# One stage for the normalisation behind attention and the last layer, with squares and sums on ScalarE

### What does this kernel compute?

```python
def _layernorm(x, axis=-1, eps=1e-05):
    m = jnp.mean(x, axis=axis, keepdims=True)
    v = jnp.var(x, axis=axis, keepdims=True)
    return (x - m) / jnp.sqrt(v + eps)
...
    x = _layernorm(x + _L1_gnn_ref(x, edge_index), axis=-1)
    x = _layernorm(x + _L2_gnn_ref(x, edge_index, edge_type_4, ...), axis=-1)
    x = _layernorm(x + _L3_gnn_ref(x, edge_attr_128, edge_index, W1, b1, W2, b2), axis=-1)
...
# the last layer
        agg = jax.ops.segment_sum(edge_attr, receivers, num_segments=x.shape[0])
        node_inputs = jnp.concatenate([x, agg], axis=-1)
        h = jax.nn.relu(node_inputs @ W1 + b1)
        x_new = h @ W2 + b2
```

### Which lines change?

The two last stages become one. The weights of the last layer are loaded in the stage before. A normalisation is split into `centre` (VectorE), `square_sums` (ScalarE: squares with an accumulated sum per tile, then the root with scale and bias) and `scale_to` (VectorE). At the scan's end and in the new stage the groups are staggered: VectorE centres a later group while ScalarE squares an earlier one. In the new stage the second normalisation of a group runs one group behind, the first two groups ahead; `scale_to` writes `X` straight from `RES`, and `b2` is added for five tiles at once.

```diff
+
+        def centre(s, dve, g, A, st, centred):
+            a = A[:, cols(g), :]
+            s.link(dve.tensor_reduce(st[:, g, 0, :], a, AX.X, ALU.add))
+            s.link(dve.tensor_scalar(st[:, g, 0, :], st[:, g, 0, :], 1.0 / D, None, ALU.mult))
+            s.link(dve.tensor_tensor(a, a, wide(st[:, g, 0, :]), ALU.subtract))
+            dve.sem_inc(centred, 1)
+
+        def square_sums(act, g, A, squared, st, small, centred, summed_up, std_out, turn):
+            act.wait_ge(centred, turn + 1)
+            for k in range(G):
+                a = act.activation(squared[:, k, :], A[:, g * G + k, :], ACT.Square, accum_out=st[:, g, 1, k:k + 1])
+            a.then_inc(summed_up, 1)
+            act.wait_ge(summed_up, turn + 1)
+            act.activation(st[:, g, 2, :], st[:, g, 1, :], ACT.Sqrt, scale=1.0 / D, bias=small[:, 0:1]).then_inc(std_out, 1)
+
+        def scale_to(s, dve, g, out, A, st, std_out, turn):
+            dve.wait_ge(std_out, turn + 1)
+            s.link(dve.reciprocal(st[:, g, 3, :], st[:, g, 2, :]))
+            s.link(dve.tensor_tensor(out[:, cols(g), :], A[:, cols(g), :], wide(st[:, g, 3, :]), ALU.mult))
...
                         act.wait_ge(roots_in, 3)
                         act.activation(V["th"], V["z"], ACT.Tanh).then_inc(roots_out, 1)
                         for g in range(NGRP):
-                            roots(act, st, std_in, std_out, g)
+                            square_sums(act, g, X, sq, st, small, centred, summed_up, std_out, g)
...
                         s.need(s.n)
+                        s.link(dve.memset(small[:], LN_EPS))
+                        centre(s, dve, 0, X, st, centred)
                         for g in range(NGRP):
-                            normalise(s, dve, g, X, sq, st, std_in, std_out, g)
+                            if g + 1 < NGRP:
+                                centre(s, dve, g + 1, X, st, centred)
+                            scale_to(s, dve, g, X, X, st, std_out, g)
...
+        Wa = sb("Wa", [P, 2, D])
+        Wb = sb("Wb", [P, D])
+        b1 = sb("b1", [P, 1])
+        b2 = sb("b2", [P, D])
         next_stage()
...
+            last_weights = sem("last_weights", ctx)
...
                     clear_last_stage(sp)
+                    sp.dma_start(Wa[:], W1m.rearrange("(a i) o -> i a o", a=2)).then_inc(last_weights, 16)
+                    sp.dma_start(Wb[:], W2m).then_inc(last_weights, 16)
+                    sp.dma_start(b1[:], b1m.rearrange("(d o) -> d o", o=1)).then_inc(last_weights, 16)
+                    sp.dma_start(b2[:], b2m.rearrange("(o d) -> o d", o=1).to_broadcast([P, D])).then_inc(last_weights, 16)
                     with beyond_cap(sp):
...
         next_stage()
         with ExitStack() as c1:
-            sq = sb("sq", [P, G, D], F32, c1)
-            st = sb("st", [P, 4, G], F32, c1)
-            own, std_in, std_out = (sem(n, c1) for n in ("own", "std_in", "std_out"))
-            with nc.Block() as block:
-                @block.sync
-                def _(sp):
-                    clear_last_stage(sp)
-
-                @block.scalar
-                def _(act):
-                    for g in range(NGRP):
-                        roots(act, st, std_in, std_out, g)
-
-                @block.vector
-                def _(dve):
-                    s = Steps(dve, own)
-                    for g in range(NGRP):
-                        normalise(s, dve, g, RES, sq, st, std_in, std_out, g)
-                        s.link(dve.tensor_copy(X[:, cols(g), :], RES[:, cols(g), :]))
-
-
-        next_stage()
-        with ExitStack() as c1:
-            Wa = sb("Wa", [P, 2, D], F32, c1)
-            Wb = sb("Wb", [P, D], F32, c1)
-            b1 = sb("b1", [P, 1], F32, c1)
-            b2 = sb("b2", [P, D], F32, c1)
             inT = [sb(f"inT{i}", [P, 2 * D], F32, c1) for i in range(2)]
             hT = [sb(f"hT{i}", [P, D], F32, c1) for i in range(2)]
-            sq = sb("sq", [P, G, D], F32, c1)
-            st = sb("st", [P, 4, G], F32, c1)
+            sq = [sb(f"sq{i}", [P, G, D], F32, c1) for i in range(2)]
+            st = [sb(f"st{i}", [P, NGRP, 4, G], F32, c1) for i in range(2)]
+            small = sb("small_term", [P, 1], F32, c1)
             in_ps = psum("in_ps", [P, 2, 512], c1)
             h_ps = psum("h_ps", [P, 2, 512], c1)
             y_ps = psum("y_ps", [P, 2, 512], c1)
-            loaded, own, turned, kept, hidden, active, outed, taken, std_in, std_out, normed = (
-                sem(n, c1) for n in ("loaded", "own", "turned", "kept", "hidden", "active", "outed", "taken", "std_in",
-                                     "std_out", "normed"))
+            own, turned, kept, hidden, active, outed, taken, ready, normed = (
+                sem(n, c1) for n in ("own", "turned", "kept", "hidden", "active", "outed", "taken", "ready", "normed"))
+            centred, summed_up, std_out = ([sem(f"{n}{i}", c1) for i in range(2)] for n in ("centred", "summed_up", "std_out"))
             out_stored = gather_sem("out_stored")
             with nc.Block() as block:
                 @block.sync
                 def _(sp):
                     clear_last_stage(sp)
-                    sp.dma_start(Wa[:], W1m.rearrange("(a i) o -> i a o", a=2)).then_inc(loaded, 16)
-                    sp.dma_start(Wb[:], W2m).then_inc(loaded, 16)
-                    sp.dma_start(b1[:], b1m.rearrange("(d o) -> d o", o=1)).then_inc(loaded, 16)
-                    sp.dma_start(b2[:], b2m.rearrange("(o d) -> o d", o=1).to_broadcast([P, D])).then_inc(loaded, 16)
 
                 @block.tensor
                 def _(pe):
                     def turn(t):
+                        if t % G == 0:
+                            pe.wait_ge(ready, t // G + 1)
                         pe.transpose(in_ps[:, t % 2, 0:D], X[:, t, :], ident[:])
                         pe.transpose(in_ps[:, t % 2, D:2 * D], ATT[:, t, :], ident[:]).then_inc(turned, 1)
 
@@ -2487,7 +2493,7 @@
                             pe.wait_ge(taken, t - 1)
                         pe.matmul(y_ps[:, t % 2, 0:D], hT[t % 2][:], Wb[:], start=True, stop=True).then_inc(outed, 1)
 
-                    pe.wait_ge(loaded, 64)
+                    pe.wait_ge(last_weights, 64)
                     turn(0)
                     for t in range(NTILE):
                         if t + 1 < NTILE:
@@ -2503,29 +2509,57 @@
                         act.wait_ge(turned, t + 1)
                         act.activation(inT[t % 2][:], in_ps[:, t % 2, 0:2 * D], ACT.Copy).then_inc(kept, 1)
 
-                    act.wait_ge(loaded, 64)
+                    def squares(i, g):
+                        square_sums(act, g, RES, sq[i], st[i], small, centred[i], summed_up[i], std_out[i], g)
+
+                    act.wait_ge(last_weights, 64)
+                    squares(0, 0)
+                    squares(0, 1)
                     keep_turned(0)
                     for t in range(NTILE):
+                        g, k = t // G, t % G
                         if t + 1 < NTILE:
                             keep_turned(t + 1)
                         act.wait_ge(hidden, t + 1)
                         act.activation(hT[t % 2][:], h_ps[:, t % 2, 0:D], ACT.Relu, bias=b1[:, 0:1]).then_inc(active, 1)
-                        if t >= G and t % G == 0:
-                            roots(act, st, std_in, std_out, t // G - 1)
-                    roots(act, st, std_in, std_out, NGRP - 1)
+                        if k == 0 and g + 2 < NGRP:
+                            squares(0, g + 2)
+                        if k == 2 and g:
+                            squares(1, g - 1)
+                    squares(1, NGRP - 1)
 
                 @block.vector
                 def _(dve):
                     s = Steps(dve, own)
-                    dve.wait_ge(loaded, 64)
+                    s.link(dve.memset(small[:], LN_EPS))
+                    dve.wait_ge(last_weights, 64)
+
+                    def features(g):
+                        scale_to(s, dve, g, X, RES, st[0], std_out[0], g)
+                        dve.sem_inc(ready, 1)
+                        s.link(dve.tensor_tensor(RES[:, cols(g), :], X[:, cols(g), :],
+                                                 b2[:].unsqueeze(1).to_broadcast([P, G, D]), ALU.add))
+
+                    def last_norm(g):
+                        scale_to(s, dve, g, RES, RES, st[1], std_out[1], g)
+                        dve.sem_inc(normed, 1)
+
+                    centre(s, dve, 0, RES, st[0], centred[0])
+                    centre(s, dve, 1, RES, st[0], centred[0])
+                    features(0)
                     for g in range(NGRP):
+                        if g + 1 < NGRP:
+                            features(g + 1)
+                        if g + 2 < NGRP:
+                            centre(s, dve, g + 2, RES, st[0], centred[0])
                         for t in range(g * G, g * G + G):
```

(7 more changed lines are left out.)

### What did one profiled run look like?

One profiled execution on the slowest core, in us unless ns is written; L12 is line 12 of the kernel. 1 busy time (PEld: TensorE's weight loads), 2 busy tenths in 40 slices (PEclk: granted clock), 3 DMA queues, 4 the chain that ended last, 5 costly groups with the idle time before them and its releaser, 6 DMA issues. The chain is left out here.

```text
span 2630.5 us, 25900 instructions
## 1 busy us (share of the span) xinstructions
PE 868.8 (33%) x4761; PEld 519.1 (20%) x4761; DVE 1722.9 (65%) x5884; ACT 596.5 (23%) x2043; POOL 1306.0 (50%) x1361
## 2 busy tenths in 40 slices
PE   1207887798920010111111320600012322232235
PEld 0103333465510010111111320300001211111114
DVE  7888889654631465656568788635566665666565
ACT  1332323100000344434345421111111111111002
POOL 2004111155025777777777510367577576776703
PEclk9857888899965555555555675855556666666667
DMA  1001121254522333333445630334445456554720
GB/s 41 0 9 64 63 77 63 80 201 141 188 49 48 86 82 81 88 89 89 89 86 93 117 92 0 125 106 117 102 124 165 136 149 127 179 162 131 137 68 25
DMA packets 212912, 254.56 MB, mean 97 GB/s; under 512 B 86865, under 2 KB 172184, under 8 KB 212748
## 3 DMA queue, kind: packets, MB, share of 16 engines
q0 software_dynamic: 45808, 85.38, 16.6%
q1 hardware_dynamic: 141372, 128.19, 16.1%
q10 hardware_dynamic: 25568, 39.33, 4.0%
HBM read 180.81 MB, written 72.01 MB: 96 GB/s over the span
## 5 line engine op out<-in xcount | busy, mean ns | idle before, releaser
L1429 POOL DMA_INDIRECT rank_rows<-m_tab,half_slots x492 | 533.4, 1084 | 234.8 <-issue 172.8
L1274 POOL DMA_INDIRECT pair<-t_tab,slot x492 | 508.6, 1034 | 236.0 <-issue 144.8
L747 PE MATMUL sum_ps<-split,adj 128*128 128x384 bf16 x1875 | 344.2, 349 | 24.4 <-issue 12.3
L1296 PE MATMUL acc<-wrow,ident 128*128 128x512 f32 x192 | 143.1, 837 | 621.8 <-DVEq L2275 621.8
L1443 PE MATMUL acc<-attr_rows,hot 128*32 128x128 f32 x1000 | 129.1, 369 | 633.4 <-ACT hot L1452 630.9
L1511 DVE TENSOR_TENSOR dot_prod<-rank_rows,X 128x640 f32<-128x640 f32 (+1 forms) x108 | 76.5, 762 | 261.7 <-DMA rank_rows<-m_tab,half_slots 230.5
L1443 PEld LDWEIGHTS acc<-attr_rows,hot 128*32 128x32 f32 x1000 | 106.8, 150 | 655.6 <-ACT hot L1452 637.2
L1465 ACT ACTIVATE dot_prod<-dot_prod 128x128 f32<-128x128 f32 x492 | 144.3, 294 | 382.5 <-DVE dot_prod L1511 382.5
L747 PEld LDWEIGHTS sum_ps<-split,adj 128*128 128x128 bf16 x1875 | 195.9, 105 | 169.8 <-issue 62.6
L1004 DVE TENSOR_SCALAR key_hot<-iota_k,edge_col 128x275 bf16<-128x275 f16 x600 | 181.9, 304 | 0.0
L1474 ACT ACTIVATE O<-O,ab 128x128 f32<-128x128 f32 x492 | 147.5, 387 | 117.8 <-DVEq L1594 117.8
(11 more groups left out here) (377 smaller groups left out, 2190.1 us busy)
## 6 DMA issues: line engine op xcount, KB each, us to landing
adj<-adj_tab SPq DMA_DIRECT2D x42, 800.0 KB, 4.3
attr_rows<-in_edge_attr_dram SPq DMA_DIRECT2D x100, 320.0 KB, 4.1
kept_rows<-keep ACTq DMA_DIRECT2D x50, 640.0 KB
kept<-kept_rows SPq DMA_DIRECT2D x48, 640.0 KB, 4.2
adj_tab<-adj SPq DMA_DIRECT2D x25, 800.0 KB, 3.5
rank_rows<-m_tab,half_slots POOLq DMA_INDIRECT x492, 2.8
pair<-t_tab,slot POOLq DMA_INDIRECT x492
kept_scores<-small ACTq DMA_DIRECT2D x50, 40.0 KB
```

Of the source, the lines that this page charges most:

```text
L747: mm = pe.matmul(out, lhs[:, h, :], split[:, h].rearrange("p a d -> p (a d)"), start=h == 0, stop=h == NTILE - 1)
L1274: pool.indirect_dma_start(rows[q][:, k, :], None, table, bass.IndirectOffsetOnAxis(ap=slot[q][:, k:k + 1], axis=0)).then_inc(rows_in[q], 16)
L1296: pe.matmul(acc[:, 0:4 * P].rearrange("p (k d) -> p k d", k=4), ident[:], rows[:, 0:4, 0:D], start=start, stop=False, skip_group_check=True)
L1429: pool.indirect_dma_start(rows[q][:, k, :], None, m_tab, bass.IndirectOffsetOnAxis(ap=slot[q // 2][:, k // G, at_k:at_k + 1], axis=0)).the ...
```

### How fast was the old version?

| | us |
|---|---|
| median of three runs | 2634.71 |
| the profiled execution | 2632.28 |
| its span | 2630.5 |
| VectorE busy | 1722.9 (65%) |
| ScalarE busy | 596.5 (23%) |
| TensorE busy | 868.8 (33%) |
| GpSimd busy | 1306.0 (50%) |

### What happened to the run time?

Change in run time: -0.69%.

The changed kernel takes 2617.61 us (median, 2615.39 to 2618.40) beside 2635.59 us for the kernel before (2632.91 to 2637.52): 18.0 us less, a ratio of 0.9931 with a 95% interval of 0.9914 to 0.9948, four runs of each. The forecast was 2617.5 us.

The account below looks back on a forecast made before the run. The prediction took VectorE to set the pace in the changed stages, with interlocked orders limiting the last one. Gains of 8 us (scan's end) and 11 us (last stage) less 2 us made 17 us: 2617.5 us, range 2609 to 2626.

Parts of the forecast that it names:

- 8 us forecast: Scan's end: the normalisation was to take 17.5 to 18.5 us in place of about 26 us, 8 us gained.
- two of six large VectorE steps: Scan's end: square and sum of each group move from VectorE to ScalarE, out of six large VectorE steps.
- The 3.0 us left for a group: Scan's end: VectorE keeps about 3.0 us a group, slightly more than ScalarE's 2.7 us, so staggering hides ScalarE.
- The interlock: Last stage: ScalarE, after a group's first tile, waits for VectorE to centre the group two ahead, reached after about 6.9 us.
- only 11 us of some 25 arrive: Last stage: near 77 us in place of 88, 11 us gained, not the 25 that VectorE's removed work suggests.
- the opening sentence of the forecast: Both changed stages: VectorE sets the pace.
- the squares: ScalarE's square and sum: about 0.29 + 0.19 = 0.48 us a tile, estimated 2.7 us a group with the root.
- 17 us each: Last stage: about 17 us for a middle group, with 6.9 us of VectorE steps, two 2.7 us squares and four tiles.
- 77 us: Last stage: middle groups about 17 us, last two 7 to 10, 8 before the first, 6 drain; near 77 us.
- The sum: Whole kernel: 8 us at the scan's end plus 11 in the last stage minus 2 gives 17 us gained.
- the loads: Ahead of the last stage: what SyncE issues earlier may cost 0 to 2 us.
- The strongest way to slower: Square and Sqrt need different ScalarE tables; fifteen groups reload twice in the interlocked chain, about 2650 us; slower had chance 0.03.

### Why was the prediction right, and which of its steps were not?

The forecast was 2617.5 us, a gain of 17 us; the kernel took 2617.61 us and gained 18.0 us. The direction and the main mechanism hold. That the number is so near is in part luck: in the last stages the errors of the forecast were 6 us each and had opposite signs.

- **Main cause: squares and sums of the normalisations left VectorE for ScalarE.** At the scan's end this and the stagger took the normalisation from 25.8 to 17.5 us (8 us forecast); that part of the change alone made the kernel 8.7 us faster (ratio 0.9970 [0.9957, 0.9983]). The last stage alone made it 8.0 us faster, and with squares and sums put back on VectorE there it was 1.6 us slower than the kernel before (1.0011 [1.0001, 1.0022]). So 9.6 us hang on ScalarE's squares in the last stage, and merging the stages, batching the additions and staggering alone bring nothing there in total. For the scan's end, stagger and squares were not tried apart; that the squares are the main part there too is worked out from the trace before, in which VectorE waited for the roots for 1.4 us only (five times 0.27 us).
- **A reading that changed nothing.** The forecast let two of six large VectorE steps leave each group of the scan's end. There they are two of five, as the sixth, the copy, stands only behind attention. The 3.0 us left for a group are right all the same: the groups came 3.1 us apart.
- **The interlock was foreseen and is real.** The step said that ScalarE, behind the first tile of a group, stands still until VectorE has centred the group two ahead, so that only 11 us of some 25 arrive. The trace shows idle times of 6.4 and 7.7 us there. With these squares moved behind the group's last tile the stage took 59.4 us in place of 71.3 us and the kernel 31.3 us less than before in place of 18.0 us. In the first group alone that is 4.4 us, at the same granted clock of TensorE (0.63); in the second and third, where it was granted 0.84 and 0.73 in place of 0.76 and 0.69, a part of the gain can be the clock's. VectorE's work, the same in both, was not the limit that remained. So the opening sentence of the forecast, that VectorE sets the pace in the changed stages, holds at the scan's end, but not in the new stage, where VectorE waited 24.6 us for TensorE's tiles.
- **Missed in size: the squares, and the last stage with them.** Their cost was set at 0.29 + 0.19 = 0.48 us a tile, 2.7 us a group with the root, by adding the durations of two rows. But square and read each start 0.10 us before the one ahead of them ends, so a tile costs 0.29 us and a group 1.9 us. The middle groups took 14.4 and 16.4 us in place of 17 us each: 3.2 us less, which is what 0.8 us for each of their four rows of squares would give, by an estimate. The stage took 71.3 us in place of 77 us; the other 2.5 us are not placed. The 77 us were no full sum either, since the first group had no term of its own: it comes out, for instance, with 12 us for that group and 17 us for the last two together, and the whole up to the end of the first group, 20 us by this, took 19.3 us.
- **Missed outright: the tail.** The sum has no term for the time behind the last scaling, and so takes it as unchanged. It grew from 10.7 to 16.2 us, for the staggered order releases the fourth group's stores only 1.9 us ahead of the fifth's, while those of the third still run, and GpSimd needs 1.29 us for each: 15 in one row. With the last scalings of groups three and four placed earlier the tail was 12.3 us, though the last scaling itself came at the same point of the stage (71.1 us beside 71.3 us). In the kernel before GpSimd paused for 3.2 to 4.0 us ahead of each group's stores, so that no group's stores stood behind those of another.
- **Slightly missed: the loads.** Issuing the weights a stage earlier was to cost 0 to 2 us. The stretch ahead of the new stage grew by 2.8 us (4.8 to 7.6 us), 2.2 us of which went away when the loads were issued a stage earlier still.
- **The sum.** The stage gained 16.7 us and not 11, the tail and the stretch ahead took back 8.3 us and not 2: 8.4 us in place of 9. With 8.3 us at the scan's end the traces give 16.7 us, as the two halves of the change measured alone do (8.7 + 8.0); the other 1.3 us of the measured 18.0 us are within the spread of the runs.
- **The tables.** The strongest way to slower, two table loads a group, did not come: each stage shows a single load of 1.28 us, which VectorE waits out once (1.27 and 1.33 us), as the forecast had it. The Trainium skill, "ScalarE: Activation LUTs", section "Table sets: the hidden batching unit", says that cheap functions such as relu and copy are in every table set, beside one costly function; the trace agrees, as copies and relu share one load with the roots in the last stage. The squares run under that load too.

### What carries over to other kernels?

When a chain is spread over engines with in-order queues, read for each wait what the waiting engine has queued behind it: an instruction that is not needed soon must not stand, with its wait, ahead of one that is; here one position was worth 12 us. Follow a stagger to its end as well: here it bunched the releases of the last groups, and their stores, which had pauses between them before, ended the kernel in one row. And take the cost of a repeated pair of instructions from the distance of their starting times, not from the sum of their durations.

### What was not expected of the hardware?

- An ACTIVATION_READ_ACCUMULATOR of 0.19 us costs a row of squares less than its length. The square of 128 x 128 (0.29 us) and the read each overlap the instruction ahead by 0.10 us, and the squares start 0.29 us apart. By an estimate from these overlaps the read adds 0.10 us a tile.
- Taking a wait away ahead of TensorE's work did not bring all of that wait's time. When the stage came 2.2 us sooner behind the attention stage, the clock granted to TensorE over the first group had a mean of 0.53 in place of 0.63 (0.50 is 1.2 GHz, 1.00 is 2.4 GHz). The second tile of that group came 3.84 us behind the first in place of 3.17 us, and the fifth 1.21 us behind the fourth in place of 0.88 us. The group grew by 1.0 us, the stage by 1.4 us.
